# Attention's keys in chunks of 64, 122 and 122, with two passes of the first chunk in one contraction

**Trace summary.** The page is one execution under the profiler, slowest core; times in us unless marked ns, Lnnn a source line. Parts: engine busy times, 40 slices in busy tenths (PEclk is TensorE's granted clock), DMA queues, the critical chain, the costliest instruction groups (busy, mean ns, idle before and its releaser), DMA issues.

```text
span 2179.5 us, 31709 instructions
## 1 busy us (share of the span) xinstructions
PE 2059.2 (94%) x9656; PEld 1676.2 (77%) x9656; DVE 1549.2 (71%) x2294; ACT 1224.8 (56%) x2567; POOL 815.2 (37%) x633
## 2 busy tenths in 40 slices
PE   6779999999999999788999999999999999999999
PEld 6567887888888887566777777777777777777777
DVE  3478888888888886795676667667666666666665
ACT  3266666676666664453555554564555455455453
POOL 1023332333333333453434434443443443444342
PEclk9889999999999999898999999999999999999999
DMA  9712333222332213421011001101101100110100
GB/s 215 167 39 59 102 95 85 77 76 73 100 93 80 83 50 128 150 88 40 1 39 39 6 34 39 39 0 39 39 0 39 39 15 24 39 39 0 39 20 20
DMA packets 148023, 127.87 MB, mean 59 GB/s; under 512 B 88720, under 2 KB 99216, under 8 KB 147936
## 3 DMA queue, kind: packets, MB, share of 16 engines
q1 hardware_dynamic: 147936, 126.89, 19.8%
HBM read 83.21 MB, written 43.65 MB: 58 GB/s over the span
## 4 chain that ended last, share of the span: by engine, by line
PE 36%; issue 9%; POOL 7%; DVE 5%; ACT 1%; DVEq 0%; POOLq 0%; ACTq 0%
PE acc L1533 22%; PE g_bank L1515 7%; PE g_bank L1519 7%; POOL a L1302 3%; DVE y L1430 3%; POOL hT L1295 2%; POOL x L1288 2%; ACT y L1364 1%; PE g_bank L1493 1%; DVE x L1447 1%; DVE w_f L1090 1%; POOL rstds L1110 0%; DVE y L1436 0%; DVE lo_peak L1101 0%; DVE stats L1068 0%
## 5 line engine op out<-in xcount | busy, mean ns | idle before, releaser
L1430 DVE SCALAR_TENSOR_TENSOR y<-g_bank,s_col,y 128x512 f32<-128x512 f32 x768 | 573.9, 747 | 415.3 <-ACT y L1364 381.6
L1533 PE MATMUL acc<-w,a 128*128 128x512 f32 x3072 | 762.2, 397 | 0.2 <-POOL a L1302 0.2
L1533 PEld LDWEIGHTS acc<-w,a 128*128 128x128 f32 x3072 | 576.2, 189 | 138.3 <-POOL a L1302 2.6
L1302 POOL TENSOR_TENSOR a<-y,a 128x512 fp32r<-128x512 f32 x256 | 331.5, 1295 | 613.4 <-ACT a L1377 612.7
L1515 PE MATMUL g_bank<-hT,w 128*128 128x512 f32 x1024 | 415.2, 405 | 31.2 <-DVE y L1430 15.5
L1519 PE MATMUL g_bank<-hT,w 128*128 128x512 f32 x1024 | 404.0, 394 | 0.0
L1364 ACT ACTIVATE y<-g_bank,b_col,s_col 128x512 f32<-128x512 f32 x256 | 199.1, 778 | 322.4 <-PE g_bank L1519 206.1
L1377 ACT ACTIVATE a<-y 128x512 fp32r<-128x512 f32 x256 | 162.2, 634 | 261.7 <-DVE y L1436 261.7
L583 POOL TENSOR_TENSOR prob<-prob,inv 128x1232 f32<-128x1232 f32 x64 | 144.1, 2251 | 432.4 <-DVE inv L765 432.4
L645 ACT ACTIVATE prob<-prob,neg_peak 128x77 f32<-128x77 f32 x1024 | 274.9, 356 | 2.2 <-DVE neg_peak L757 2.2
L1515 PEld LDWEIGHTS g_bank<-hT,w 128*128 128x128 f32 x1024 | 193.6, 189 | 93.8 <-DVE y L1430 26.2
(11 more groups left out here) (90 smaller groups left out, 2210.9 us busy)
## 6 DMA issues: line engine op xcount, KB each, us to landing
x_sb<-in_x SPq DMA_DIRECT2D x16, 1024.0 KB, 6.0
res<-in_x SPq DMA_DIRECT2D x64, 256.0 KB, 3.1
x_kept_dram<-res SPq DMA_DIRECT2D x64, 256.0 KB, 2.0
x<-x_kept_dram SPq DMA_DIRECT2D x16, 1024.0 KB, 5.3
out_x<-x SPq DMA_DIRECT2D x64, 256.0 KB, 2.0
w_codes<-in_fc_q SPq DMA_DIRECT2D x32, 256.0 KB, 3.0
k_kept_dram<-k_out SPq DMA_DIRECT2D x32, 154.0 KB, 6.1
k_diag<-k_kept_dram SPq DMA_DIRECT2D x64, 77.0 KB, 3.5
```

The costliest lines, as they stand in the source:

```text
L1302: nc.gpsimd.tensor_tensor(a[:, f % 2, LO, :], y[:, f % 2, :], a[:, f % 2, HI, :].bitcast(F32), ALU.subtract).then_inc(a_lo, 1)
L1430: nc.vector.scalar_tensor_tensor(out=y[:, f % 2, :], in0=g_bank[k][:, :], scalar=s1_col[:, k, f:f + 1], in1=y[:, f % 2, :], op0=ALU.mult, ...
L1533: mm = nc.tensor.matmul(acc[:, t, :], a[:, f % 2, s, t * P:(t + 1) * P], w[f][:, W2 + m, :], start=(f == 0 and i == 0), stop=(f == NF - 1 ...
```

**Old kernel.**

| what | value |
| --- | --- |
| time, median of 3 runs | 2179.84 us |
| span of the profiled execution | 2179.5 us |
| PE busy, whole span | 2059.2 us (94%) |
| VectorE (DVE) busy, whole span | 1549.2 us (71%) |
| PE busy from 300 to 700 us (attention) | 386.67 of 400 us |
| VectorE busy from 300 to 700 us | 344.42 of 400 us |
| ScalarE (ACT) busy from 300 to 700 us | 271.92 of 400 us |
| granted TensorE clock from 300 to 700 us | 1.00 of full |

**Computes.**

```python
def _L0_xattn_ref(query, key_in, value, mask, w_q, b_q, w_k, b_k, w_v, b_v, w_out, b_out):
    q = _split_heads(query @ w_q.T + b_q)
    k = _split_heads(key_in @ w_k.T + b_k)
    v = _split_heads(value @ w_v.T + b_v)
    scores = jnp.einsum('bhqd,bhkd->bhqk', q, k) / jnp.sqrt(jnp.float32(D_K))
    scores = jnp.where(mask == 0, jnp.float32(-1000000000.0), scores)
    attn = jax.nn.softmax(scores, axis=-1)
    out = jnp.einsum('bhqk,bhkd->bhqd', attn, v)
    out = out.transpose(0, 2, 1, 3).reshape(query.shape[0], -1, D_MODEL)
    return out @ w_out.T + b_out
...
x = x + _L0_xattn_ref(_layernorm(x, axis=-1), ctx_1024, ctx_1024, mask_Bx1xSxS2_ik0, ...)
x = x + _L0_ffn_ref(_layernorm(x, axis=-1), ...)
```

**Modification.** The chunks end at keys 64, 186 and 308. For the first chunk, the low part of the weights is written to partitions 64 to 127 of the tile that holds the high part, and partitions 64 to 127 of `v_diag` hold a second copy of the values' high part there (and stay zero beside the values' low part). One matmul over 128 rows then does the passes high by high and high by low, and a second one does low by high. The first chunk's transposes take 128 columns of probabilities, of which 64 are used.

```diff
-CUTS = (0, 103, 206, GK)
+STACK = 64
+CUTS = (0, STACK, 186, GK)
...
             if a < b:
-                out.append((t, a - CUTS[t], a - j * KEYS, b - a, j))
+                out.append((t, a - CUTS[t], a - j * KEYS, b - a, j, 2 * KT))
+                if t == 0:
+                    out.append((t, STACK + a - CUTS[t], a - j * KEYS, b - a, j, KT))
...
-                    for t, row, key, n, j in value_pieces():
+                    for t, row, key, n, j, parts in value_pieces():
                         sp.dma_start(
-                            v_diag[row:row + n, par, t, :, j * DK:(j + 1) * DK].bitcast(F32),
-                            one(seqs, b)[:, key:key + n, :, j * DK:(j + 1) * DK]
+                            v_diag[row:row + n, par, t, 0:parts, j * DK:(j + 1) * DK].bitcast(F32),
+                            one(seqs, b)[:, key:key + n, 0:parts, j * DK:(j + 1) * DK]
...
             def t_los(b, g, t):
                 n = CUTS[t + 1] - CUTS[t]
+                to = pT[0:n, g % 2, LO, t, :] if t else pT[STACK:2 * STACK, g % 2, HI, t, :]
                 dve.wait_ge(t_hi, (b * KT + g) * 3 + (t + 1))
-                nc.vector.tensor_tensor(pT[0:n, g % 2, LO, t, :], tbank[bank_of(f"T{g}{t}", b)][0:n, :],
+                nc.vector.tensor_tensor(to, tbank[bank_of(f"T{g}{t}", b)][0:n, :],
                                         pT[0:n, g % 2, HI, t, :].bitcast(F32), ALU.subtract).then_inc(t_lo, 1)
...
                 to = free_tile_bank(f"T{g}{t}", b)
+                n = CUTS[t + 1] - CUTS[t] if t else P
                 for tt in range(TT):
-                    mm = nc.tensor.transpose(to[0:CUTS[t + 1] - CUTS[t], tt * P:(tt + 1) * P],
-                                             prob[:, g, tt, CUTS[t]:CUTS[t + 1]], ident[:, :])
+                    mm = nc.tensor.transpose(to[0:n, tt * P:(tt + 1) * P], prob[:, g, tt, CUTS[t]:CUTS[t] + n],
+                                             ident[:, :])
...
                     for t in range(3):
                         n = CUTS[t + 1] - CUTS[t]
-                        for i, (s, m) in enumerate(PASSES):
-                            mm = nc.tensor.matmul(to[:, :], v_diag[0:n, par, t, s * KT + g, :],
-                                                  pT[0:n, g % 2, m, t, :],
+                        passes = [(n, s, m) for s, m in PASSES] if t else [(2 * STACK, HI, HI), (2 * STACK, LO, HI)]
+                        for i, (rows, s, m) in enumerate(passes):
+                            mm = nc.tensor.matmul(to[:, :], v_diag[0:rows, par, t, s * KT + g, :],
+                                                  pT[0:rows, g % 2, m, t, :],
                                                   start=(t == 0 and i == 0), stop=(t == 2 and i == 2))
```

**Effect.** The edit hardly moved the run time (-0.45%).

The changed kernel takes 2171.02 us (median of 4 runs, 2169.88 to 2171.83) against 2179.89 us of the kernel before beside it: ratio 0.9955, 95% interval 0.9941 to 0.9969. By the medians it is 8.9 us faster, by the interval of the ratio 6.8 to 12.9 us; 11.2 us had been forecast.

The account below looks back on a forecast made before the run. TensorE was taken to set the pace of attention. Removing 64 matmuls at 0.232 us gives 14.9 us, less 3.7 us lost in the sequences' first steps: 11.2 us, so 2169 us, with 2163.5 to 2176 us expected.

Parts of the forecast that it names:

- The price of one matmul: In attention's value product on TensorE: matmuls overlap, so one costs 0.232 us; 64 removed make 14.9 us.
- One saving of four lost: In a sequence's first step TensorE waits 1.07 us for gapless VectorE; a shorter product lengthens this: 3.7 us lost in all.
- The second step's saving kept: In a sequence's second step VectorE waits 0.35 us for the values' copy, which comes earlier now, so 0.232 us holds.
- The step that failed: ScalarE's and VectorE's copies cover 64 instead of 103 partitions, same 512 elements in each, so they cost the same: nothing added.
- The risk named: VectorE's low part written from partitions 0-63 to 64-127 takes 0.5 us more per group: 32 us, 2200 us; slower 0.05.

**Why the prediction was right in its mechanism and a few microseconds too high in the gain.**

**The cause.** The change takes out one of nine matmuls of 512 columns per group of heads while TensorE sets the pace of attention, and the kernel falls from 2179.89 to 2171.02 us, by 8.9 us. In the traces the mean sequence, of 16, falls from 46.92 to 46.43 us, which makes 7.9 us; the last 1 us is no more than runs of one kernel differ by, and owes nothing to the forecast's mechanism. Putting a ninth matmul back, with all else of the change, gives 47.14 us a sequence and a kernel 4.1 us slower than the kernel before beside it: the gain is the removed matmul. Removing it is worth 0.71 us a sequence, and the rest of the change takes back 0.22 us.

**The price of one matmul** had been read from the distance between starts, 2.09 us / 9 = 0.232 us, and not from its duration of about 400 ns. That was right: three savings of it are 0.70 us, against the 0.71 us measured.

**One saving of four lost.** A sequence has four steps, and each loses one matmul. The prediction said that in the first step TensorE waits for a VectorE that runs without a gap, so that a shorter product only makes the wait longer. Right: the stretch from the step before to the transposes that wait went from 11.91 to 11.99 us, and the wait from 1.07 to 1.4 us. With the mask's bias moved to a place where it takes 0.31 us in place of 1.9 us, the wait was gone and the change was worth 0.81 us a sequence in place of 0.49 us.

**The second step's saving kept.** The prediction said that VectorE itself waits in the second step for an input that comes earlier now, so that this saving holds. Only half right: 0.11 us of 0.23 us arrived (the stretch across this step went from 11.04 to 10.93 us).

**The step that failed** is the sentence that the copies, among them VectorE's subtractions for the low parts, cover fewer partitions with the same 512 elements and so cost the same. One subtraction does take the same (683 ns against 678 ns), but the one that writes partitions 64 to 127, and the one behind it, each begin about 0.12 us later than they did: VectorE no longer overlaps them with the instruction in front. With the write put back to the partitions that it reads, and 64 partitions still, the pair of subtractions takes 1.27 us again in place of 1.41 us, and a sequence takes 46.19 us in place of 46.43 us. These 0.24 us, 3.8 us in 16 sequences, are the term that the sum lacked: without it a sequence gains 46.92 - 46.19 = 0.73 us, 11.7 us in 16, nearly the 11.2 us of the forecast. The whole times are too coarse to show the term: by its ratio to the kernel before beside it (0.9956) the kernel without the write across partitions is no faster than the changed one (0.9955). The cost showed in the two steps that wait for VectorE (they gained -0.08 and 0.11 us in place of 0 and 0.23 us; the other two gained 0.24 and 0.26 us), and nowhere else.

The Trainium skill, on the page "VectorE: DVE Perf Modes", section "Two Vector instructions with no wait between them", states, as a model, that an instruction whose output starts in another group of 32 partitions than the last output into the same memory starts only when every earlier one has finished. The trace agrees for both: the start of the write to partition 64 moved from 0.08 us ahead of the end of the instruction in front to 0.03 us behind it, and the next subtraction, which writes from partition 0 again, from about 0.09 us ahead to about 0.04 us behind.

**The risk named** was that this same write would take VectorE 0.5 us longer in each of 64 groups and cost 32 us. The place was right and the size was not: it costs VectorE 0.23 us a group, and only two of the four steps pay half of that. It stood as a risk and not as a term of the sum, so the 11.2 us were too high by what it did cost.

**What to carry to other kernels.**

Price a removed matmul by the distance between starts, and then ask at each place where it stood which wait ends next: behind a wait for another engine the saving vanishes, and that engine's own new costs are paid there. Look not only at how long an instruction takes but at when it may start: the overlap with its neighbours is part of its cost. When an instruction takes long without reason, look for an end that coincides on another engine before shortening its work.

**What the runs showed of the hardware that was not expected.**

A VectorE instruction of one SBUF input (the mask's bias) on four int32 elements per partition took 1.83 us while GpSimd multiplied 1232 elements for 2.25 us, and both ended within 0.02 us; on all 308 elements it took 1.93 us beside that product and 0.31 us while GpSimd was idle. Not every VectorE instruction waits like this: in the kernel before, two statistics instructions took 1.28 us together and ended at 477.76 us, ahead of the end of the GpSimd product that ran from 476.03 to 478.28 us. Moving the bias ahead of three VectorE instructions made the kernel before 18.9 us faster (2172.45 to 2153.6 us), twice what the studied change gained. The Trainium skill, on the page "SBUF — State Buffer", section "SBUF: two separate sides", describes a port pair that GpSimd shares with a VectorE instruction that runs in a two-port mode or has two SBUF inputs; the lock is exclusive, and whichever starts first holds it for a whole instruction. The order of the starts (GpSimd at 458.61 us, VectorE at 459.05 us) and the ends that coincide agree with it; in which mode the bias ran, no run here shows.

Writing VectorE's result to partitions 64 to 127 from inputs at 0 to 63 left the instruction's own duration nearly as it was (683 ns, and 672 ns with the write put back) and moved two starts by about 0.12 us each.
